# Splitting the remainder subtractions of an fp32r MLP between VectorE and GpSimd, with two raw weight buffers and reordered block ends

**Profiler page.** The page is one execution under the profiler, slowest core; times in us unless marked ns, Lnnn a source line. Parts: engine busy times, 40 slices in busy tenths (PEclk is TensorE's granted clock), DMA queues, the critical chain, the costliest instruction groups (busy, mean ns, idle before and its releaser), DMA issues. The chain is left out here.

```text
span 845.9 us, 14828 instructions
## 1 busy us (share of the span) xinstructions
PE 703.0 (83%) x4155; PEld 601.7 (71%) x4155; DVE 555.9 (66%) x1281; ACT 414.2 (49%) x1092; POOL 470.4 (56%) x486
## 2 busy tenths in 40 slices
PE   5999999948898767889876688996767898888998
PEld 4787888737787656778765677875756787776776
DVE  5686776676666667667666756666684667653755
ACT  3775432544555545545554545555454455645221
POOL 1466103228888771888868088886715888740000
PEclk9999999969999997999999899999998999999999
DMA  8865512104333150333324032333212433120112
GB/s 311 327 257 196 191 51 69 39 0 145 119 119 119 59 163 2 124 120 109 117 87 139 7 117 92 117 115 119 84 60 110 143 119 111 66 73 1 50 51 99
DMA packets 32917, 92.93 MB, mean 110 GB/s; under 512 B 5552, under 2 KB 6128, under 8 KB 31312
## 3 DMA queue, kind: packets, MB, share of 16 engines
q1 hardware_dynamic: 22160, 60.92, 20.6%
q0 software_dynamic: 10320, 30.94, 10.1%
q10 hardware_dynamic: 368, 0.29, 0.2%
HBM read 82.17 MB, written 9.96 MB: 109 GB/s over the span
## 5 line engine op out<-in xcount | busy, mean ns | idle before, releaser
L657 POOL TENSOR_TENSOR gu_lo<-gu_raw,gu_hi 128x256 fp32r<-128x256 f32 x132 | 114.5, 868 | 103.6 <-ACT gu_hi L735 102.3
L657 POOL TENSOR_TENSOR gu_lo<-gu_sum,gu_hi 128x256 fp32r<-128x256 f32 x132 | 120.5, 913 | 47.3 <-DVE s_two L1314 38.2
L702 POOL DMA_INDIRECT ab<-in_ab,idx_tab x88 | 103.5, 1176 | 20.3 <-issue 16.9
L735 ACT ACTIVATE act_hi<-act_f 128x512 fp32r<-128x512 f32 x44 | 27.8, 632 | 118.8 <-DVE act_f L1492 118.8
L735 ACT ACTIVATE gu_hi<-gu_raw 128x256 fp32r<-128x256 f32 x132 | 54.6, 413 | 63.7 <-DMA gu_raw<-in_gu 53.4
L1314 DVE TENSOR_TENSOR gu_sum<-gu_raw 128x256 f32<-128x256 f32 x88 | 55.6, 632 | 44.4 <-DMA gu_raw<-in_gu 39.4
L1620 PE MATMUL psG<-xt_lo,gu_hi 128*128 128x256 f32 x264 | 76.0, 288 | 0.0
L1619 PE MATMUL psX<-xt_hi,gu_hi 128*128 128x256 f32 x132 | 42.0, 318 | 40.4 <-DVE ad L1016 40.4
L1619 PE MATMUL psD<-act_hi,dn_hi 128*128 128x512 f32 x176 | 75.4, 429 | 0.0
L1620 PE MATMUL psD<-act_lo,dn_hi 128*128 128x512 f32 x176 | 72.3, 411 | 0.0
L1619 PE MATMUL psG<-xt_hi,gu_hi 128*128 128x256 f32 x198 | 58.2, 294 | 16.9 <-DVE act_f L1417 14.9
(11 more groups left out here) (415 smaller groups left out, 2348.0 us busy)
## 6 DMA issues: line engine op xcount, KB each, us to landing
gu_raw<-in_gu SPq DMA_DIRECT2D x44, 512.0 KB, 3.5
dn_raw<-in_dn SPq DMA_DIRECT2D x44, 256.0 KB
cond_w_raw<-in_cond_w SPq DMA_DIRECT2D x8, 1024.0 KB, 10.0
x_all<-in_x_t SPq DMA_DIRECT2D x4, 1024.0 KB, 7.8
out_t<-x_all SPq DMA_DIRECT2D x15, 256.0 KB, 2.1
tok<-h_scratch SPq DMA_DIRECT2D x3, 1024.0 KB, 5.6
ab<-in_ab,idx_tab POOLq DMA_INDIRECT x88, 4.5
kraw<-in_kern SPq DMA_DIRECT2D x1, 1024.0 KB
```

The lines of the kernel that those rows point to most:

```text
L657: pool.tensor_tensor(dst, x, hi, ALU.subtract).then_inc(s, 1)
L702: pool.indirect_dma_start(ab[:, par, g, :], None, a["ab"], bass.IndirectOffsetOnAxis(idx_tab[:, NGT * t + g, fc:fc + 1], 0)).then_inc(S[f" ...
L735: act.activation(dst, x, ACT.Copy).then_inc(s, n)
```

**Timings so far.**

| What | Value |
|---|---|
| Median of 3 runs | 849.48 us (845.45 to 857.68) |
| Profiled execution | 847.77 us, span 845.9 us |
| TensorE matmul (PE) | 703.0 us busy, 83% |
| TensorE weight load (PEld) | 601.7 us busy, 71% |
| VectorE (DVE) | 555.9 us busy, 66% |
| ScalarE (ACT) | 414.2 us busy, 49% |
| GpSimd (POOL) | 470.4 us busy, 56% |
| Granted TensorE clock, mean | 0.965 |

**Task.**

```python
# x: 64 items x 32 tokens x 512 features = 2048 tokens
x = x + layer0(x)          # expert linear by item id, then linear + LoRA
# layer 1: per item an adapter r = itok_B_2_6[item]
gate = x @ Wg.T + 0.5 * (x @ A_gate[r].T) @ B_gate[r].T      # F = 1376 features
up   = x @ Wu.T + 0.5 * (x @ A_up[r].T)   @ B_up[r].T
act  = silu(gate) * up
down = act @ Wd.T + 0.5 * (act @ A_down[r].T) @ B_down[r].T  # back to 512
x = x + (down @ W.T + b + routed_lora(down))                 # rank chosen by a softmax
```

**Patch.**

`gu_raw` gets a second buffer, and the load of a step's weights is issued two steps ahead. The seven `gu_lo` move from GpSimd to VectorE, between the final sums; `dn_lo` and the token remainders of a block's start (`low_t`) move from VectorE to GpSimd. `ab`, the gathered LoRA rows, goes from two buffers to one, and so does the place of `s_two`. The `ad` transpose stands one down group earlier, and its split is done at the end of the step before, not at the start of its own. `columns` (register loads of token places) moves behind `act_hi` and `act_lo`. `put_h` of a block moves into the first step of the next one, and the splits of T1 to T4 are reordered.

```diff
-        gu_raw = sb("gu_raw", [P, 2 * D], F32)
+        gu_raw = sb("gu_raw", [P, 2, 2 * D], F32)
-        s_two = sb("s_two", [P, 2 * P], F32)
-        ab = sb("ab", [P, 2, NGT, STAB], F32)
+        ab = sb("ab", [P, NGT, STAB], F32)
# SyncE
-            def load_gu(fc, n):
-                sp.wait_ge(S["gu_lo_s"], UNITS_W * n)
+            def load_gu(fc, n, par):
+                if not isinstance(n, int) or n > 1:
+                    sp.wait_ge(S["gu_lo_s"], UNITS_W * (n - 1))
-                        load_gu(fc + 1, n + 1)
+                        load_gu(fc + 2, n + 2, par)
# GpSimd
-                pool.wait_ge(S["bu_hi_s"], max(n - 1, 0))
-                pool.wait_ge(S["bu_lo_s"], max(n - 1, 0))
+                pool.wait_ge(S["bu_hi_s"], n)
+                pool.wait_ge(S["bu_lo_s"], n)
-            def low_gu(n):
-                for u in range(UNITS_W):
-                    pool.wait_ge(S["gu_hi_s"], UNITS_W * n + u + 1)
-                    if u == U_S1:
-                        pool.wait_ge(S["gu_add"], len(SUMS) * n + 2)
-                    low(gu_lo[:, u, :], weight_sum(u), gu_hi[:, u, :], S["gu_lo_s"])
+            def low_t(t):
+                for k, u in enumerate((T1, T2, T4, T3)):
+                    pool.wait_ge(S["xt_hi_s"], 4 * t + k + 1)
+                    low(xt_lo[:, u], T_SUM[k][:], XT[t][:, u], S["xt_lo_s"])
             for n in range(NF * NTB):
                 t, fc = divmod(n, NF)
-                if n + 1 < NF * NTB:
-                    low_gu(n + 1)
+                pool.wait_ge(S["dn_hi_s"], n + 1)
+                low(dn_lo[:, n % 2, :], dn_raw[:], dn_hi[:, n % 2, :], S["dn_lo_s"])
                 if n + 2 < NF * NTB:
                     rows(n + 2)
...
+                if last(fc) and t < NTB - 1:
+                    low_t(t + 1)
# ScalarE, a step
-                    act.wait_ge(S["ad_ps"], n + 1)
-                    act.wait_ge(S["dn_ps"], max(n - 1, 0) if isinstance(n, int) else n - 1)
-                    high(ad[:, par, :]...)
+                    if first:
+                        high_ad(n, par)
...
                         high_bu(1 - par, m + par)
-                    columns(act, fc, t, taken, placed)
+                    if not last(fc):
+                        high_ad(n + 1, 1 - par)
+                    if first and t:
+                        put_h(t - 1, put)
                     act.wait_ge(S["act_f_s"], n + 1)
                     high(act_hi[:, par, :], act_f[:], S["act_hi_s"])
+                    columns(act, fc, t, taken, placed)
# ScalarE, a block's end
                     high_at(t + 1)
+                    high_t(t + 1, (0, 1))
                 act.wait_ge(S["td_m"], t + 1)
                 high(td_hi[:], tm[:, 1, :], S["td_hi_s"])
                 high(td_lo[0:HALF], tm[0:HALF, 1, :], S["td_hi_s"])
                 if t < NTB - 1:
+                    high_t(t + 1, (2, 3))
                     high_tg(t + 1, 0)
                     high_tg(t + 1, 1)
-                    high_t(t + 1)
-                put_h(t, placed)
# VectorE, a step
-                    low(ad lo ...)
+                    if first:
+                        low_ad(n, par)
                     if more:
-                        add_weights(0, n + 1, n)
+                        add_weights(0, n + 1, 1 - par, n)
+                        low_gu(U_A11, n + 1, 1 - par)
                     dve.wait_ge(S["act_f_s"], n)
                     final(silu[:, 0:GT], 0, psX, n)
                     if more:
-                        add_weights(1, n + 1, n)
-                    dve.wait_ge(S["dn_hi_s"], n + 1)
-                    low(dn_lo[:, par, :], dn_raw[:], dn_hi[:, par, :], S["dn_lo_s"])
+                        add_weights(1, n + 1, 1 - par, n)
+                        low_gu(U_S1, n + 1, 1 - par)
+                        low_gu(U_A12, n + 1, 1 - par)
                     final(silu[:, GT:TB], 1, psU, n)
                     if more:
-                        add_weights(2, n + 1, n)
-                        add_weights(3, n + 1, n)
+                        add_weights(2, n + 1, 1 - par, n)
+                        low_gu(U_S2, n + 1, 1 - par)
+                        low_gu(U_S4, n + 1, 1 - par)
+                        low_gu(U_A22, n + 1, 1 - par)
+                        add_weights(3, n + 1, 1 - par, n)
                     dve.wait_ge(S["act_lo_s"], n)
                     final(act_f[:, 0:GT], 2, psX, n)
-                    columns(dve, fc, t, taken, placed)
                     if more:
-                        low_bu(1 - par, n + 1)
+                        low_gu(U_S3, n + 1, 1 - par)
                     final(act_f[:, GT:TB], 3, psG, n)
...
                     dve.tensor_tensor(act_f[:], act_f[:], silu[:], ALU.mult).then_inc(S["act_f_s"], 1)
+                    if not last(fc):
+                        low_ad(n + 1, 1 - par)
+                    if more:
+                        low_bu(1 - par, n + 1)
+                    dve.wait_ge(S["act_hi_s"], n + 1)
+                    low(act_lo[:, par, :], act_f[:], act_hi[:, par, :], S["act_lo_s"])
+                    if first and t:
+                        put_h(t - 1, put)
+                    columns(dve, fc, t, taken, placed)
# TensorE
-                        down(1 - par, n, isinstance(fc, int) and fc == 1, False, {0: lora_last, 2: turn_next})
+                        down(1 - par, n, isinstance(fc, int) and fc == 1, False, {0: lora_last, 1: turn_next})
```

More of the change, by code:

```diff
@@ L528, in scattered, with weight_sum @@
                 eng.wait_ge(S[f"c_st{ring}"], 16 * (len(range(ring, NBLK, RING)) - 1))
-        def weight_sum(u):
+        def weight_sum(u, par):
             raw = {U_A11: 0, U_A12: 1, U_A22: 3}
-            if u in raw:
-                return gu_raw[:, raw[u] * 2 * P:(raw[u] + 1) * 2 * P]
-            return s_two[:] if u == U_S2 else gu_sum[:, u, :]
+            return gu_raw[:, par, raw[u] * 2 * P:(raw[u] + 1) * 2 * P] if u in raw else gu_sum[:, u, :]
         def ae_of(t):
@@ L595, in load_h0 @@
                 sp.dma_start(TOK[t % 2][:], h0_rows[t]).then_inc(S[f"h0_in{t % 2}"], 16)
-            def load_gu(fc, n):
-                sp.wait_ge(S["gu_lo_s"], UNITS_W * n)
-                sp.dma_start(gu_raw[:], a["gu"][bass.ds(fc, 1), :, :].rearrange("f p n -> (f p) n")
+            def load_gu(fc, n, par):
+                if not isinstance(n, int) or n > 1:
+                    sp.wait_ge(S["gu_lo_s"], UNITS_W * (n - 1))
+                sp.dma_start(gu_raw[:, par, :], a["gu"][bass.ds(fc, 1), :, :].rearrange("f p n -> (f p) n")
                              ).then_inc(S["gu_in"], 16)
@@ L606, in _ @@
             load_h0(1)
-            load_gu(0, 0)
+            load_gu(0, 0, 0)
+            load_gu(1, 1, 1)
             load_h0(2)
@@ L621, in load @@
                 def load(fc, n, m, par):
-                    if not last(fc):
-                        load_gu(fc + 1, n + 1)
+                    if not last(fc) and not last(fc, 1):
+                        load_gu(fc + 2, n + 2, par)
                     elif t < NTB - 1:
[L625 to L628, removed]
+                        load_gu(fc + 2 - NF, n + 2, par)
                     sp.wait_ge(S["dn_hi_s"], n)
@@ L633, in load @@
                                  ).then_inc(S["dn_in"], 16)
-                chunks(sp, t, load, 2, 1)
+                    if isinstance(fc, int) and fc == 0 and t == NTB - 1:
+                        sp.wait_ge(S["tg_ps"], NTB)
+                        sp.dma_start(wf_raw[:], a["wf"]).then_inc(S["late_in"], 16)
+                chunks(sp, t, load, 1, 2)
             for t in range(NTB):
@@ L697, in rows @@
                 (t, fc), par = divmod(n, NF), n % 2
-                pool.wait_ge(S["bu_hi_s"], max(n - 1, 0))
-                pool.wait_ge(S["bu_lo_s"], max(n - 1, 0))
+                pool.wait_ge(S["bu_hi_s"], n)
+                pool.wait_ge(S["bu_lo_s"], n)
                 pool.wait_ge(S["ad_ps"], max(n - 1, 0))
                 for g in range(NGT):
-                    pool.indirect_dma_start(ab[:, par, g, :], None, a["ab"],
+                    pool.indirect_dma_start(ab[:, g, :], None, a["ab"],
                                             bass.IndirectOffsetOnAxis(idx_tab[:, NGT * t + g, fc:fc + 1], 0)
@@ L718, in _ @@
             rows(1)
-            low_gu(0)
+            low_t(0)
             for n in range(NF * NTB):
                 t, fc = divmod(n, NF)
-                if n + 1 < NF * NTB:
-                    low_gu(n + 1)
+                pool.wait_ge(S["dn_hi_s"], n + 1)
+                low(dn_lo[:, n % 2, :], dn_raw[:], dn_hi[:, n % 2, :], S["dn_lo_s"])
                 if n + 2 < NF * NTB:
@@ L827, in high_h0, with high_gu @@
                     high(HT0[t % 2][0][:, c, :], H0_BANK[c][:], S["h0t_hi"])
-            def high_gu(u, n, k=None):
+            def high_gu(u, n, par, k=None):
                 if k is not None:
@@ L836, in high_gu @@
```

(113 more changed lines are left out.)

**Estimate beforehand.** TensorE was taken to set the MLP's time, with waits in between. From 849.5 us, 64 us of waits returned and 16 us of VectorE lateness added gave 801.5 us, predicted as 802 us, range 782 to 830 us.

**Outcome.** Run time went down by 4.7%.

The changed kernel takes 810.9 us (median of 3 runs, 809.37 to 811.18) against 849.48 us; the ratio is 0.9525, 95% interval 0.9412 to 0.9639. It is faster, inside the predicted range of 782 to 830 us and 9 us slower than the predicted 802 us.

What follows compares the result with a forecast made beforehand.

Steps and rivals of the forecast that it cites:

- The wait for `ad`: TensorE's largest wait in the MLP, 55.6 us in 41 waits; the earlier `ad` split returns some 40 us.
- The snapshots: TensorE's waits for ScalarE's snapshots, 9.4 and 7.8 us; the second raw buffer returns some 14 of 17.2 us.
- The token remainders: TensorE's waits at block starts; moving them to GpSimd and the later `put_h` return some 10 of 12.9 us.
- The wait of psG for VectorE's final sum: TensorE's wait for VectorE's final sums of psG, left where it is at 20.7 us.
- VectorE was to be 16 us late: VectorE in a block's last steps and first: an estimated 1 us late in each of 16 steps, 16 us.
- 64 us back: TensorE's waits: the total expected back from `ad`, snapshots and token remainders, 64 us.
- The predicted way to a slower kernel: VectorE limits all 44 steps; at 0.5 us more each, 872 us. Chance of slower by over 2%: 0.03.

**Why the prediction was right, and which steps of it were wrong.**

**The main cause.** The kernel got faster because two things were done together: the split of `ad` left the chain that TensorE waited for (55.6 us of waits, 5.0 us after), and the seven weight remainders of a step moved from GpSimd to VectorE. Taken out of the changed kernel (810.9 us) one at a time, each costs most or all of the gain: with the weight remainders back on GpSimd it took 852.6 us, with the split of `ad` back at its step's start 861.3 us (some 20 us of that, by an estimate, because other work of ScalarE stood ahead of it there). The early split alone, put into the kernel before, gave 836.7 us against 850.3 us: 40.5 us of waits for `ad` went, and 28.5 us came back as waits for ScalarE's snapshots. The second raw buffer is worth some 10 of the 38.6 us: with one buffer the changed kernel took 821.0 us.

By what path the move of the weight remainders gives its part is not shown. With them on GpSimd TensorE waited 53.1 us for snapshots, not 36.3, and 19.1 us for the remainders themselves; so GpSimd was both in VectorE's way and late with its own results. How long VectorE's weight sums were held doesn't account for it: 74.7 us of work when next to nothing holds them, they were busy for 118.6 us before, 113.4 us with the remainders back on GpSimd, and still 108.9 us in the changed kernel. Where in a step they were held may matter more than how long.

**The wait for `ad` was to give back some 40 of 55.6 us.** The wait did go, by 50.6 us, more than forecast. But the time didn't follow wait by wait: alone, the early split took 40.5 us of these waits away and gained 13.6 us.

**The snapshots were to give back some 14 of 17.2 us, since the second raw buffer lets ScalarE work on time.** This step failed, in sign: all waits for snapshots rose from 19.2 to 36.3 us. The reason given holds for the early snapshots (the waits of 9.4 us of the units that write psU are gone, and with one buffer 11.5 us come back). The late ones were lost to something the prediction did not weigh, GpSimd's new `dn_lo`: while it ran for 1.30 us VectorE's weight sum for S4 was held up, 1.84 us in place of 0.42, and the last snapshot is made behind that sum. With `dn_lo` cut to 8 columns the changed kernel took 771.4 us, with all of it on VectorE 776.8 us, and the waits for snapshots were 17.4 and 16.0 us. The cost of moving work between the two engines was predicted as the work; the larger cost is their overlap, 34 us. The rows for it stood in the trace before: a weight sum took 0.42 us in one place and 0.89 or 3.08 us in others, each time beside a subtraction on GpSimd.

**The token remainders were to give back some 10 of 12.9 us.** They gave 3.0 us: the waits at the later blocks are gone, but at the first block there is one of 9.9 us (5.7 us before), since GpSimd now makes them there. At the later block ends a wait for `at_lo`, the remainder of the LoRA-A product, took their place: 14.6 us in all, against 3.2 us (counted below, with VectorE).

**The wait of psG for VectorE's final sum was to stay at 20.7 us.** It fell to 4.8 us. No run isolates why.

**VectorE was to be 16 us late in the last steps of a block and the first.** At a block's end it was late, and by more; the first step shows little of it. The waits of psX for a final sum, 13.3 us, are new, and all but 0.5 us of them lie near the end of the first three blocks. The longest stands behind register loads, token sums and the split of `fix_b` on VectorE, as the prediction had it (VectorE, then TensorE):

```profile
278.22 1.22 DVE L1424 TENSOR_TENSOR t_one<-x_all 128x64 f32 x8 [2.17 <-issue]
279.37 1.17 DVE L1424 TENSOR_TENSOR t_three<-x_all 128x64 f32 x8
280.45 1.21 DVE L1027 TENSOR_TENSOR bd_lo<-fix_b,bd_hi 64x1024 fp32r<-64x1024 f32 x1
...
282.26 0.41 DVE L1430 TENSOR_TENSOR silu<-psX,snap 128x256 f32<-128x256 f32 x1
...
282.80 0.58 PE L1647 MATMUL psX<-xt_first_hi,gu_hi 128*128 128x256 f32 x1 [3.42 <-DVE silu L1430]
```

With the 11.4 us more for `at_lo` that is 24.7 us; another 7.5 us of new waits of psX, for a final sum at a step's end, are spread over the blocks. The steps got no longer for it on the whole, since the waits for `ad` and for psG that lay in them went: taken from one `silu` of ScalarE to the next, steps 7 to 9 of the four blocks (counted from 0) took 161.0 us before and 157.9 us now, step 0 took 45.5 and 43.2 us, and the block ends 93.2 and 90.2 us. No run isolates `put_h`, the register loads or the order of the splits of T1 to T4, so their shares stay open.

**The sum.** 64 us back and 16 us lost made 802 us; 810.9 us came out. That it came so close was luck in part, as errors of opposite sign met. Against the forecast the snapshots were over 30 us worse (36.3 us where some 3 were expected), the token remainders 7 us and VectorE's lateness some 9 us; the waits for `ad` were 10.6 us and those of psG 15.9 us better. The predicted way to a slower kernel, VectorE as the limit of every step, did not come about: a plain step, in the middle of a block, went from 10.91 to 10.51 us.

**What to carry to other kernels.**

Before work is moved between VectorE and GpSimd, look in the timeline at one form of VectorE instruction whose duration varies, and at what GpSimd does in its longest instances: the price of an offloaded subtraction is what it stops, not what it takes. Here the better place for a 0.69 us subtraction was the engine that was busy 78% of the span. And when a chain is cut at one wait, price the change with the next wait in line: a part that removes 40 us of waits may give 14 us alone and be indispensable in a group.

**What the runs showed of the hardware.**

A VectorE subtraction or sum with both inputs in SBUF is held up by a GpSimd subtraction beside it: 1.84 us beside a GpSimd instruction of 1.30 us, 0.42 us alone. A VectorE instruction with one of its inputs in PSUM isn't held, as this stretch of the kernel before shows (GpSimd, then VectorE); all 176 final sums of that trace took 0.41 to 0.43 us:

```profile
403.74 0.74 POOL L657 TENSOR_TENSOR gu_lo<-gu_sum,gu_hi 128x256 fp32r<-128x256 f32 x1 [0.43 <-DVE s_two L1314]
404.44 1.19 POOL L657 TENSOR_TENSOR gu_lo<-gu_raw,gu_hi 128x256 fp32r<-128x256 f32 x1
...
403.94 1.09 DVE L1016 TENSOR_TENSOR dn_lo<-dn_raw,dn_hi 128x512 fp32r<-128x512 f32 x1 [0.34 <-ACT dn_hi L735]
404.95 0.41 DVE L1417 TENSOR_TENSOR silu<-psU,snap 128x256 f32<-128x256 f32 x1
405.28 0.63 DVE L1314 TENSOR_TENSOR gu_sum<-gu_raw,s_two 128x256 f32<-128x256 f32 x1
```

The Trainium skill, page "SBUF — State Buffer", section "Who interferes with whom", states both: a VectorE instruction with two SBUF inputs contends with a GpSimd instruction that reads SBUF, for a pair of ports that is an exclusive lock, and one with at most one SBUF input, outside the two-port modes, does not contend. The traces agree on both, with the durations above.

More surprising was that VectorE doesn't always get a turn between GpSimd's instructions: four subtractions of GpSimd in a row held one sum for 3.08 us, until after the fourth. In the stretch above it did get one: `dn_lo`, 0.69 us alone, ended at 405.03 us, and there GpSimd's instruction was the long one, 1.19 us where its neighbour took 0.74. So the holding goes both ways. Nor did starting first always help: by the profile the sum of 1.84 us began 0.25 us ahead of GpSimd's instruction. What decides who waits is open.

After a long wait TensorE ran at half its clock. With the `ad` split at its step's start it waited for 3.86 us, until 430.98 us of the span. Its granted clock was 1.00 of full speed (2.4 GHz) before, 0.50 (1.2 GHz) from 431.4 to 434.0 us, and 1.00 again from 435 us; at the lower level it started 256-column matmuls 0.21 us apart in place of 0.12 us. The mean granted clock of that kernel was 0.930 against 0.960 in the changed one, so part of its 861.3 us is clock.
